# Preparing the third FFN weight in eight pieces behind the attention of the first tile

**Profiler page.** The page is one execution under the profiler, slowest core; times in us unless marked ns, Lnnn a source line. Parts: engine busy times, 40 slices in busy tenths (PEclk is TensorE's granted clock), DMA queues, the critical chain, the costliest instruction groups (busy, mean ns, idle before and its releaser), DMA issues.

```text
span 2051.1 us, 19817 instructions; the slowest of 8 cores (2036.6 to 2051.1 us)
## 1 busy us (share of the span) xinstructions
PE 1595.5 (78%) x7980; PEld 976.1 (48%) x8032; DVE 547.8 (27%) x667; ACT 191.8 (9%) x280; POOL 271.6 (13%) x245
## 2 busy tenths in 40 slices
PE   3950087886987998789688897889689798779798
PEld 0420026885432435787233434779233343778443
DVE  2311443320013632330021633231020624331011
ACT  0000001110000011110000001110010001111010
POOL 0211600000131500000032410000031230000022
PEclk9885568986998988897899897997799897898799
DMA  8366302005114100102411310200520310200311
GB/s 252 83 164 164 82 0 83 1 1 157 50 50 128 61 9 19 64 1 64 143 42 41 124 41 0 83 1 1 165 75 28 144 41 0 83 1 1 123 58 66
DMA packets 100017, 138.14 MB, mean 67 GB/s; under 512 B 2596, under 2 KB 72488, under 8 KB 99704
## 3 DMA queue, kind: packets, MB, share of 16 engines
q1 hardware_dynamic: 96168, 121.99, 19.1%
q0 software_dynamic: 3760, 14.88, 2.1%
HBM read 115.89 MB, written 20.97 MB: 67 GB/s over the span
## 4 chain that ended last, share of the span: by engine, by line
PE 65%; DMA 9%; DVE 9%; issue 5%; ACT 4%; SPq 3%; POOL 2%; DVEq 2%; POOLq 1%; ACTq 0%
PE psA L177 31%; PE psB L177 25%; PE psS L177 8%; SPq L177 3%; DVE pbuf L177 3%; DMA wslot<-w_wo 2%; DMA wslot<-hl_wr_l 2%; POOL xmix L177 2%; DVE lbuf L177 2%; DMA scr<-w_wvf 2%; DMA scr<-w_wkf 2%; DVEq L177 2%; POOLq L177 1%; ACT pbuf L177 1%; DVE lrow L177 1%
## 5 line engine op out<-in xcount | busy, mean ns | idle before, releaser
L177 PE MATMUL psA<-xmix,wslot 128*128 128x512 bf16 x736 | 195.2, 424 | 100.9 <-DMA wslot<-hl_wr_l 67.2
L177 PE MATMUL psA<-asub,wslot 128*128 128x112 f32 (+1 forms) x1280 | 204.5, 327 | 79.0 <-DVE xnbuf L177 35.1
L177 PEld LDWEIGHTS psA<-asub,wslot 128*128 128x128 f32 x1280 | 194.7, 240 | 84.5 <-issue 84.5
L177 PE MATMUL psB<-asub,wslot 128*128 128x112 f32 (+1 forms) x1280 | 191.6, 314 | 0.0
L177 PE MATMUL psA<-xnbuf,wslot 128*128 128x512 f32 x384 | 181.3, 621 | 10.5 <-DVE xnbuf L177 10.3
L177 PEld LDWEIGHTS psB<-asub,wslot 128*128 128x128 f32 x1280 | 185.9, 231 | 0.0
L177 PEld LDWEIGHTS psA<-xmix,wslot 128*128 128x128 bf16 x768 | 81.9, 108 | 209.2 <-issue 139.9
L177 PE MATMUL psB<-xmix,wslot 128*128 128x512 bf16 x764 | 170.1, 379 | 0.6 <-issue 0.6
L177 POOL CAST xmix<-pbuf 128x512 bf16<-128x512 f32 x64 | 50.7, 792 | 656.5 <-ACT pbuf L177 563.2
L177 PE MATMUL psA<-pbuf,selq 128*16 128x512 f32 x64 | 32.5, 635 | 131.9 <-DVE pbuf L177 130.5
L177 PE MATMUL psB<-xnbuf,wslot 128*128 128x512 f32 (+1 forms) x384 | 127.3, 480 | 0.0
(11 more groups left out here) (91 smaller groups left out, 1474.7 us busy)
## 6 DMA issues: line engine op xcount, KB each, us to landing
wslot<-w_wq SPq DMA_DIRECT2D x8, 2048.0 KB, 19.3
wslot<-w_wo SPq DMA_DIRECT2D x8, 2048.0 KB, 11.8
wslot<-hl_wr_h SPq DMA_DIRECT2D x8, 1024.0 KB, 8.9
wslot<-hl_wr_l SPq DMA_DIRECT2D x8, 1024.0 KB, 9.8
wslot<-hl_wkf_h SPq DMA_DIRECT2D x8, 1024.0 KB, 9.3
wslot<-hl_wkf_l SPq DMA_DIRECT2D x8, 1024.0 KB, 19.5
wslot<-hl_wvf_h SPq DMA_DIRECT2D x8, 1024.0 KB, 5.5
wslot<-hl_wvf_l SPq DMA_DIRECT2D x8, 1024.0 KB, 8.2
```

The lines of the kernel that those rows point to most:

```text
L177: inst = getattr(eng, attr)(*a, **kw)
```

**Timings so far.**

| | before |
|---|---|
| time, median of 3 runs | 2060.92 us (2050.05 to 2069.0) |
| time of the profiled execution | 2052.65 us |
| its span on the slowest core (core 0) | 2051.1 us |
| spans of all cores | 2036.6 to 2051.1 us |
| PE busy | 1595.5 us (78%) |
| DVE, POOL, ACT busy | 547.8, 271.6, 191.8 us |
| mean busy share of the DMA engines over 68 to 222 us | 60% |
| PE busy in 68 to 222 us, in 222 to 307 us | 64.59, 41.62 us |
| longest idle of PE in the first 350 us | 125.5 us, ended by DVE writing pbuf |
| share of the last chain: PE, DMA, DVE | 65%, 9%, 9% |

**Computes.**

```python
xn = _layernorm(x)                       # x: (4, 4096, 1024) float32
# attention: 16 heads, 4 kv heads, head dim 64, rms norm on q and k, alibi, window 16
attn = softmax(q @ k.T * scale + bias) @ v @ wo.T
# channel mix
x_prev = concatenate([zeros, xn[:, :-1, :]], axis=1)
xr = mu_r * xn + (1.0 - mu_r) * x_prev
xk = mu_k * xn + (1.0 - mu_k) * x_prev
r = sigmoid(xr @ W_r.T)
k_act = square(relu(xk @ W_k.T))
return x + attn + r * (k_act @ W_v.T)
```

**Patch.** Only wr and wkf are now prepared before the attention of tile 0, by the same steps as before. The mixed activations wait for the stores of wkf instead of those of wvf. The weight wvf is prepared after the attention of tile 0: eight pieces of two chunks by 512 columns, staged in the first 1024 columns of `xbuf`, split in columns 2048 to 3071 of the same buffer, by VectorE and GpSimd in turn. There each load waits for the split before it, and each split waits for the stores before it. The load of x for tile 1, which writes `xbuf`, waits for the last of these stores. In the order of SyncE's queue the pieces stand behind the loads of wkf and ahead of the load of the second half of wr.

```diff
-        PREP = {"po": 0, "pv": 0, "pg": 0}
-        def emit_prep(stats_t):
...
-            for nm in ["wr", "wkf", "wvf"]:
-                for half in range(2):
...
+        PREP = {"pv": 0, "pg": 0, "pi": 0}
+
+        def emit_prep(nm, stage, first_gate):
+            pi = PREP["pi"]
+            for half in range(2):
...
@@
             if tt == 0:
-                emit_prep(STATS_T)
+                emit_prep("wr", scr, (s_t.h, STATS_T))
+                emit_prep("wkf", scr, None)
@@
                 if tt == 0 and idx == 0:
-                    G.wait_ge(s_po.h, PREP["po"])
+                    G.wait_ge(s_po.h, prep_done[("wkf", 1)])
                 if tt == 0 and idx == NCH:
-                    G.wait_ge(s_po.h, PREP["po"])
+                    G.wait_ge(s_po.h, prep_done[("wkf", 1)])
@@
             wkf_info = [load_weight_half_hl("wkf", 0, 0), load_weight_half_hl("wkf", 1, 2)]
+            if tt == 0:
+                SY.wait_ge(s_v.h, YADDS_V)
+                xbufbf = xbuf.bitcast(BF16)
+                pi_q = 0
+                prev_split = None
+                prev_out = None
+                for halfq in range(2):
+                    for q in range(4):
+                        eng = V if pi_q % 2 == 0 else G
+                        s_eng = s_v if pi_q % 2 == 0 else s_g
+                        if prev_split is not None:
+                            SY.wait_ge(prev_split[0], prev_split[1])
+                        s_p.inc(SY.dma_start(
+                            out=xbuf[:, 0:1024].rearrange("p (c o) -> p c o", o=512),
+                            in_=prep_src["wvf"][:, 2 * q:2 * q + 2,
+                                                512 * halfq:512 * halfq + 512]), 16)
+                        eng.wait_ge(s_p.h, s_p.n)
+                        if prev_out is not None:
+                            eng.wait_ge(s_po.h, prev_out)
+                        hiq = xbufbf[:, 4096:5120]
+                        loq = xbufbf[:, 5120:6144]
+                        eng.tensor_copy(hiq, xbuf[:, 0:1024])
+                        eng.drain()
+                        s_eng.inc(eng.tensor_tensor(loq, xbuf[:, 0:1024], hiq,
+                                                    op=ALU.subtract))
+                        PREP["pv" if eng is V else "pg"] = s_eng.n
+                        SY.wait_ge(s_eng.h, s_eng.n)
+                        s_po.inc(SY.dma_start(
+                            out=whl3["wvf"][0][:, 2 * q:2 * q + 2,
+                                               512 * halfq:512 * halfq + 512],
+                            in_=hiq.rearrange("p (c o) -> p c o", o=512)), 16)
+                        s_po.inc(SY.dma_start(
+                            out=whl3["wvf"][1][:, 2 * q:2 * q + 2,
+                                               512 * halfq:512 * halfq + 512],
+                            in_=loq.rearrange("p (c o) -> p c o", o=512)), 16)
+                        prev_split = (s_eng.h, s_eng.n)
+                        prev_out = s_po.n
+                        pi_q += 1
+                    prep_done[("wvf", halfq)] = s_po.n
             if tt + 1 < NT:
                 G.wait_ge(s_v.h, YADDS_V)
+                if tt == 0:
+                    G.wait_ge(s_po.h, prep_done[("wvf", 1)])
                 s_x.inc(G.dma_start(
```

More of the change, by code:

```diff
@@ L343, in build_program @@
         prep_done = {}
-        PREP = {"po": 0, "pv": 0, "pg": 0}
-        def emit_prep(stats_t):
-            pi = 0
-            pv_cnt = {id(V): 0, id(G): 0}
-            for nm in ["wr", "wkf", "wvf"]:
-                for half in range(2):
[L351 to L382, removed]
@@ new lines, in build_program @@
+        PREP = {"pv": 0, "pg": 0, "pi": 0}
+        def emit_prep(nm, stage, first_gate):
+            pi = PREP["pi"]
+            for half in range(2):
+                eng = V if pi % 2 == 0 else G
+                s_eng = s_v if pi % 2 == 0 else s_g
+                if first_gate is not None and half == 0:
+                    SY.wait_ge(first_gate[0], first_gate[1])
+                if pi > 0:
+                    pe, s_pe = (G, s_g) if pi % 2 == 0 else (V, s_v)
+                    if PREP["pv" if pe is V else "pg"]:
+                        SY.wait_ge(s_pe.h, PREP["pv" if pe is V else "pg"])
+                s_p.inc(SY.dma_start(
+                    out=stage[:, 0:4096].rearrange("p (c o) -> p c o", o=512),
+                    in_=prep_src[nm][:, :, 512 * half:512 * half + 512]), 16)
+                eng.wait_ge(s_p.h, s_p.n)
+                if pi > 0:
+                    eng.wait_ge(s_po.h, 32 * pi)
+                hi = xmixbf_st[:, 0:4096]
+                lo = xmixbf_st[:, 4096:8192]
+                eng.tensor_copy(hi, stage[:, 0:4096])
+                eng.drain()
+                s_eng.inc(eng.tensor_tensor(lo, stage[:, 0:4096], hi,
+                                            op=ALU.subtract))
+                PREP["pv" if eng is V else "pg"] = s_eng.n
+                SY.wait_ge(s_eng.h, s_eng.n)
+                s_po.inc(SY.dma_start(
+                    out=whl3[nm][0][:, :, 512 * half:512 * half + 512],
+                    in_=hi.rearrange("p (c o) -> p c o", o=512)), 16)
+                s_po.inc(SY.dma_start(
+                    out=whl3[nm][1][:, :, 512 * half:512 * half + 512],
+                    in_=lo.rearrange("p (c o) -> p c o", o=512)), 16)
+                prep_done[(nm, half)] = s_po.n
+                pi += 1
+            PREP["pi"] = pi
```

**Outcome.** The edit cost 0.64% of the run time.

The changed kernel takes 2075.04 us (median of 35 runs, 2057.98 to 2269.58), the kernel before 2061.66 us (36 runs). The ratio is 1.0064 with a 95% interval of 1.0043 to 1.0086: slower by 13.3 us, between 9 and 18. In some runs of both kernels the cores of one die take over 1% longer at a lower clock; these runs explain the high end of the spread and are left out of the ratio.

The account below looks back on a forecast made before the run. TensorE's waits in tile 0 were taken to decide: 53.5 us saved in front, 72 us lost waiting for the second wr load and 3 us to the clock, +21.5 us, giving 2082 us, range 2063 to 2100.

Parts of the forecast that it names:

- the other delayed loads keep their slack: Behind tile 0's k phase: the delayed x load and wvf loads keep slack; no time was added for them.
- The front: Before tile 0's attention: the last preparation store lands near 167.5 us instead of 221.0, taking 53.5 us off the path.
- The delay behind the attention: Tile 0, TensorE's wait for the second half of wr: eight serial pieces ahead of it restart TensorE 72 us later.
- Three terms of that sum: First split done at 510.5 us; seven more pieces at 9.3 us each, ending near 576; wr landing at 588.
- The clock after the gap: TensorE's restart after the long wr wait in tile 0: perhaps 3 us more at the lower clock.
- the sum: Whole kernel: -53.5 + 72 + 3 = +21.5 us, paid once, in tile 0.
- The way not to be slower: Pieces behind the attention overlap better and cost 6.5 us each: delay 52 us, time stays at 2060 us.

Follow-up runs that it names:

- the front alone: The changed kernel with the eight wvf pieces taken out, the x load back in its old place and wkf's halves read for wvf: 1996.99 us, ratio 0.9704.

**Why the prediction was right.**

**The sign and the size.** The prediction was 2082 us, 21.5 us more than before, in a range of 2063 to 2100 us; measured were 2075.04 us and 13.3 us more (9 to 18). The outcome it held likeliest, slower by over 1% (0.53), did not come; slower within 1% did (0.40 for within 1% either way). The main cause is the one it named: the second half of wr is loaded from the same in-order queue of SyncE that now first carries the eight serial pieces of the wvf preparation. TensorE's wait for this load grew from 19.4 to 85.8 us (means of the cores), more than the shorter preparation in front gives back. Three runs carry this. With the pieces taken out, the kernel took 61 us less than before the change. With the pieces added to the old kernel, it took 55 us more, with the same wait at 84.4 us. With all the work kept and only the wr load put ahead of the pieces, the wait fell to 12.1 us and the kernel was 12.6 us faster than before the change, 26 us better than the change as made. So the place in the queue decides between a small gain and a small loss. It is not the whole cost of the pieces: with the front alone the gain was 61 us, and of the 74 us between that and the change as made, 48 stay when the order is mended, because the stall goes on to the k results, which VectorE and GpSimd take only behind their last pieces. The prediction speaks of no cost of that kind, and as the change is made none shows: the time from the end of the attention to the end of the k phase grew by 66.7 us and the wait for wr alone by 66.4. That also bears out its statement that the other delayed loads keep their slack. One more run belongs to the account: holding back the load of x for tile 1 in the old kernel, with no preparation moved, also gave 12.6 us, so even in the better order no gain from moving the preparation is shown beyond that.

**The front.** Predicted were 53.5 us, the old end of the last store (221.0 us) less an estimate of the new one (167.5 us). In the traces of core 6 the first squares of q reach TensorE at 201.23 instead of 255.56 us, 54.3 us earlier. That held. In the kernel with the front alone the end of tile 0's k phase came 54.1 us earlier as a mean of the cores.

**The delay behind the attention.** Predicted were 72 us at TensorE; the wait grew by 66.4 us. Three terms of that sum were off, by about -8, -4 and +5 us, here against core 6 of the changed kernel. That the total came within 6 us owes something to the third going the other way.

- From the end of the attention to the end of the first split 27 us were estimated; it was 18.9 (438.4 to 457.3 us). The estimate took over the 16.1 us in which the queue had accepted the wkf loads before; now it took 6.6 us. Most of the 16 us were the doing of the x load of tile 1, which the change holds back; the first piece itself took 12.3 us, 1.5 more than estimated. With the old kernel and only the x load held back, the last of these loads was accepted in 3.67 us instead of 12.68 on core 2, and that kernel took 12.6 us less than before.
- A piece was put at 9.3 us; seven of them took 61.3 us (457.37 to 518.67 us), 8.8 each. The splits were sized well, 0.69 + 1.24 us on VectorE and 1.05 + 2.13 on GpSimd, against 1.9 and 3.1 estimated. The seven loads took 4.1 to 5.1 us, not 5.5.
- From the last split to the landing of wr 12 us were put in (the prediction says "about 11", the 11.14 us that the same load took before, and then adds 12); it was 17 us (518.7 to 535.8), 15.64 us of them from the issue of the second of its two transfers. These two share the DMA engines with the last stores of the pieces, 0.5 MB, and with the x load of tile 1, 2.1 MB, which GpSimd issues at 523.13 us: the loads of wvf on the same core, of the same size but without that company, had a median of 8.6 us for the second transfer. So the x load was moved off the wkf loads and onto the wr load. What that collision costs was not measured by a run of its own.

The Trainium skill, in DMA: Bandwidth & Descriptors, section Anatomy of one DMA, gives about 2.0 us of fixed time per transfer and 436 GB/s for transfers issued by GpSimd; for a load of 0.52 MB with 0.52 MB of stores ahead of it that is an estimate of 4.4 us, and the trace roughly agrees with 4.1 to 5.1 us, though these transfers are issued by SyncE.

**The clock after the gap.** Predicted were 3 us for restarting at the lower clock behind the longer gap. The stretch from the end of the wait for wr to the end of the k phase shows almost none of it: 64.9 us on core 6 after (536.06 to 600.93) and 64.2 us on core 0 before (515.71 to 579.91). TensorE had restarted behind a gap of 21.0 us before too, so nearly all of the cost was already paid: its first 23 matmuls took 7.8 us after and 7.1 us before.

**What was not in the sum.** The end of the attention came only 48.7 us earlier as a mean, not 54, because four of the eight cores ran the attention of tile 0 at a lower granted clock in the profiled execution. Here the same stretch on core 6, of the changed kernel and of the one with the front alone, whose program is the same up to there (columns: stretch, its length, busy time of PE, PEld, DVE, ACT and POOL with instructions, granted clock, DMA share, GB/s):

```profile
201.00:438.00 237.00, 203.38 (x1214) 167.57 (x1217) 70.04 (x91) 30.28 (x41) 1.90 (x2) 0.72 0.06 18
```

```profile
201.00:438.00 237.00, 197.08 (x1263) 156.20 (x1261) 69.19 (x90) 32.41 (x44) 1.26 (x2) 0.82 0.12 39
```

The clock was 0.72 against 0.82, and the attention ended at 438.4 against 421.7 us. 0.72 and 0.82 are means over stretches at several levels. With the front alone these are full and half clock (2.4 and 1.2 GHz); in the changed kernel's execution core 6 has a third one: from 301 to 321 us its granted clock was 0.81 throughout, where the kernel with the front alone had 1.00. Cores 2, 3, 6 and 7 had this level, cores 0, 1, 4 and 5 did not. The two groups settle how far the sum holds:

| mean over four cores, change against before, us | cores 0, 1, 4, 5 | cores 2, 3, 6, 7 |
|---|---|---|
| end of the attention of tile 0 | -55.4 | -42.0 |
| end of the k phase of tile 0 | +12.2 | +23.7 |

On the cores without the third level the change costs 12.2 us, close to what its two halves add up to when each is made alone (-54.1 and +63.5, so +9.4). The mean of 18.0 us over all cores contains this clock.

Could the clock alone make the kernel slower? The timed runs speak against it. Of the 23 runs of the changed kernel that count, the 6 in which every core had a mean clock of 0.847 or more took 2058.0 to 2064.4 us, the other 17 took 2063.8 to 2080.3 us. Of the kernel before, timed beside the experiments, 12 such runs took 2041.5 to 2055.4 us and the 4 others 2061.4 to 2066.9 us. The change is slower in both groups, though not all of these runs were on the same chip. Whether the third level comes more often with the change than without is open; if it does, some of the 13.3 us are its doing.

**The way not to be slower.** The prediction named it as pieces of 6.5 us each. They took 8.8 us, since each waits for the split before it and the split waits for its load. Nothing of this chain overlapped, and that way did not come about.

**What stays open.** In time the parts add up to -61 + 55 = -6 us, where the whole is +13.3. Their intervals (16 and 10 us to either side) leave room for that difference only at their edge; the traces (+9.4 for the parts, +12.2 for the whole on the cores without the third level) lie nearer to each other.

**What to carry to other kernels.**

When work is moved off a stall into a later phase, look first at which in-order queue it enters and what stands behind it there: a load that TensorE waits for goes ahead of background transfers that wait for other engines. Then ask the same of each engine that does the moved work, since here more than half of the cost went on to the k results once the queue was in order (36.5 of 66.7 us). A chain of small pieces through one staging buffer costs its full latency each time, 8.8 us for 0.5 MB here, and a big load that is not needed soon should not start together with one that is: holding it back gave as much here, 12.6 us, as moving the whole preparation in the better order.

**What the runs showed that was not expected.**

- The x load of tile 1, needed only 100 us later, cost the old kernel about 7 us of TensorE's time in tile 0: holding it back took the mean wait for wr from 19.4 to 11.9 us. The time fell by 12.6 us (5 to 20).
- GpSimd's own stream stands still after it issues the x load when it has work behind it: 10.25 us to its next subtraction on core 5 of the kernel with the wr load ahead of the pieces (10.4 to 13.3 us between two of its operations over the eight cores). In the changed kernel GpSimd has nothing to do there until 566.44 us, and it doesn't show.
- The third clock level in the attention came to two cores of each die (a mean granted clock of 0.72 to 0.74 over 201 to 438 us on cores 2, 3, 6 and 7) and not to the other two (0.81 to 0.82, a mean of full and half clock). The Trainium skill, in TensorE: Matmul & The Clock Gate, Part 1, has a peak-current limiter that takes a whole die at once to 13/16 of the full clock, 81.2%. The level agrees with the 0.81 of this trace; the reach does not, since it was half of each die.
